# Moving GpSimd's first three sums of w times v between the folds of q, splitting one eviction, and deferring one table wait

## What was changed

GpSimd's fold of q is cut in two functions: the first two of its four operations (`halve_q`), which read xt, and the last two (`fold_q`), which read their results. The three first sums of w times v now stand between the two; the three late sums stay behind. VectorE makes the folds of step 0 in the old order. ScalarE evicts the first high part of w in two pieces with a count of their own (`w_hi_made` now counts three a step), and TensorE's matmuls that use it go by that piece first. TensorE's wait for the 16-bit table moves from ahead of step 0 to step 1, where the table is first read.

```diff
--- before.py
+++ after.py
@@ -441,7 +441,8 @@
 
                     for y in range(2):
                         to = (mine, other)[y]
-                        pe.wait_ge(w_hi_made, 2 * c + y + 1)
+                        if y == 1:
+                            pe.wait_ge(w_hi_made, 3 * c + 3)
                         for half in range(2):
                             if y == 0 and c + 1 < STEPS:
                                 pe.wait_ge(q_used, 2 * (c + 1) + half + 1)
@@ -449,8 +450,10 @@
                                 pe.wait_ge(term_made, 12 * c)
                             else:
                                 pe.wait_ge(w_lo_made, 2 * c + half + 1)
-                            for row in range(2):
-                                for j in range(2):
+                            for j in range(2):
+                                if y == 0 and half == 0:
+                                    pe.wait_ge(w_hi_made, 3 * c + j + 1)
+                                for row in range(2):
                                     for h in range(2):
                                         pe.matmul(pair(to, half)[:, row, :], w_tab[:, h, 2 * half + row, j, :],
                                                   wt16[:, 0, 2 * y + j, :], start=(j == 0 and h == 0), stop=False)
@@ -501,12 +504,13 @@
                 v_spectra(0, 0, X(0))
                 q_spectra(0, X(0))
                 pe.wait_ge(table_loaded, 16)
-                pe.wait_ge(table16_loaded, 16)
 
                 def step(i, par, phase):
                     mine, other = X(par), X(1 - par)
                     if i >= 1:
                         turn_w(i - 1, other)
+                        if i == 1:
+                            pe.wait_ge(table16_loaded, 16)
                         w_spectra(i - 1, mine, other)
                     if i < STEPS:
                         correlate(i, mine)
@@ -550,10 +554,11 @@
                 def copy_w(c, four):
                     if c >= 1:
                         act.wait_ge(wspec_made, 4 * c)
-                    for y in range(2):
-                        act.wait_ge(w_turned, 2 * c + y + 1)
-                        act.activation(wt16[:, 0, 2 * y:2 * y + 2, :], pair(four, y), ACT.Copy,
-                                       scale=UP).then_inc(w_hi_made, 1)
+                    act.wait_ge(w_turned, 2 * c + 1)
+                    for j in range(2):
+                        act.activation(wt16[:, 0, j, :], pair(four, 0)[:, j, :], ACT.Copy, scale=UP).then_inc(w_hi_made, 1)
+                    act.wait_ge(w_turned, 2 * c + 2)
+                    act.activation(wt16[:, 0, 2:4, :], pair(four, 1), ACT.Copy, scale=UP).then_inc(w_hi_made, 1)
 
                 def copy_odd(i, four):
                     if i >= 1:
@@ -704,7 +709,7 @@
                     if c >= 1:
                         dve.wait_ge(wspec_made, 4 * c)
                     for y in range(2):
-                        dve.wait_ge(w_hi_made, 2 * c + y + 1)
+                        dve.wait_ge(w_hi_made, 3 * c + 2 + y)
                         dve.scalar_tensor_tensor(out=wt16[:, 1, 2 * y:2 * y + 2, :], in0=pair(four, y), scalar=UP,
                                                  in1=wt16[:, 0, 2 * y:2 * y + 2, :], op0=ALU.mult, op1=ALU.subtract)\
                             .then_inc(w_lo_made, 1)
@@ -861,17 +866,23 @@
                 turned = bank[7][:, 0:8].rearrange("p (s w h) -> p s w h", s=2, w=2)
                 dve.tensor_copy(ln1_scale[:, :].rearrange("p (s h) -> p s h", s=2), turned[:, :, 0, :])
                 dve.tensor_copy(ln1_bias[:, :].rearrange("p (s h) -> p s h", s=2), turned[:, :, 1, :]).then_inc(ln1_ready, 1)
+                halve_q(dve, 0)
                 fold_q(dve, 0)
                 dve.wait_ge(gates_ready, 1)
                 steps(dve, step)
 
-            def fold_q(eng, i):
+            def halve_q(eng, i):
 
                 if i >= 1:
-                    eng.wait_ge(q_made, 2 * i)
+                    eng.wait_ge(q_folded, 4 * i)
                 eng.wait_ge(x_normed, 4 * (i + 1))
                 eng.tensor_tensor(qf[:, 0:2, :], xt[:, 0:4:2, :], xt[:, 1:4:2, :], ALU.add).then_inc(q_folded, 1)
                 eng.tensor_tensor(qf[:, 2:4, :], xt[:, 0:4:2, :], xt[:, 1:4:2, :], ALU.subtract).then_inc(q_folded, 1)
+
+            def fold_q(eng, i):
+
+                if i >= 1:
+                    eng.wait_ge(q_made, 2 * i)
                 eng.wait_ge(q_folded, 4 * i + 2)
                 eng.tensor_tensor(q_sym[:, 0:2, :], qf[:, 0:4:2, :], qf[:, 1:4:2, :], ALU.add).then_inc(q_folded, 1)
                 eng.tensor_tensor(q_sym[:, 2:4, :], qf[:, 0:4:2, :], qf[:, 1:4:2, :], ALU.subtract).then_inc(q_folded, 1)
@@ -897,13 +908,12 @@
                     pool.tensor_tensor(prod_a[:, 0:2, :], prod_a[:, 0:2, :], prod_b[:, 0:2, :], ALU.add)\
                         .then_inc(prod_made, 1)
 
-                def sum_wv(c):
+                def sum_wv(c, first, last):
                     o0r, o0i, o1r, o1i = spec_o[:, 0, 0:2, :], spec_o[:, 0, 2:4, :], spec_o[:, 1, 0:2, :], spec_o[:, 1, 2:4, :]
                     t, late = [term[:, n] for n in range(4)], [pair(prod_b, n) for n in range(2)]
                     todo = [(o0r, ALU.add, t[2], 5, 0), (o0i, ALU.subtract, t[0], 6, 0), (o1r, ALU.add, t[3], 7, 0),
                             (o0r, ALU.add, late[0], 9, 1), (o0r, ALU.add, t[2], 11, 4), (o0i, ALU.add, late[1], 12, 2)]
-
-                    for to, sign, buffer, made, own in todo if c + 1 < STEPS else todo[0:3]:
+                    for to, sign, buffer, made, own in todo[first:last]:
                         pool.wait_ge(term_made, 12 * c + made)
                         if own:
                             pool.wait_ge(term_added, 6 * c + own)
@@ -940,9 +950,14 @@
                     if i == 0:
                         join_v(1)
                     if i + 1 < STEPS:
+                        halve_q(pool, i + 1)
+                    if i >= 1:
+                        sum_wv(i - 1, 0, 3)
+                    if i + 1 < STEPS:
                         fold_q(pool, i + 1)
-                    if i >= 1:
-                        sum_wv(i - 1)
+
+                    if 1 <= i < STEPS:
+                        sum_wv(i - 1, 3, 6)
 
                 steps(pool, step)
```

## The program it belongs to

```python
def _autocorrelation(Q, K, V):            # 8 heads of 256 columns; K = V = ctx
    qf = jnp.fft.fft(q, axis=2)
    kf = jnp.fft.fft(k, axis=2)
    corr = jnp.fft.ifft(qf * jnp.conj(kf), axis=2).real
    topk = int(C * np.log(L))
    w, idx = jax.lax.top_k(corr.transpose(0, 1, 3, 2), topk)
    w = jax.nn.softmax(w, axis=-1)
    pos = jnp.arange(L)[:, None]
    out = jnp.zeros_like(v)
    for i in range(topk):
        g = jnp.minimum(idx[:, :, None, :, i] + pos, L - 1)
        out = out + w[:, :, None, :, i] * jnp.take_along_axis(v, g, axis=2)
...
x = x + jnp.tanh(g_xattn[0]) * _autocorrelation(_layernorm(x), ctx, ctx)
x = x + jnp.tanh(g_ffn[0]) * ffn(_layernorm(x))     # base linear layer plus gated experts
```

## Baseline

| | before |
|---|---|
| median of 3 runs | 2975.56 us (2974.8 to 2982.65) |
| time of the profiled execution | 2978.79 us |
| span of the profiled execution | 2977.0 us |
| busy: PE, DVE, ACT, POOL | 2821.0 (95%), 1553.0 (52%), 1088.2 (37%), 1662.5 (56%) us |
| granted TensorE clock, mean | 0.989 |

### Its profile

How to read it: one execution, slowest core, us unless ns; L and a number is a source line. 1 busy time by engine, 2 the same in 40 slices (tenths; PEclk the granted TensorE clock), 3 DMA queues, 4 the chain that set the end, 5 groups by cost and what they waited for, 6 DMA issues and landing times.

```text
span 2977.0 us, 36063 instructions
## 1 busy us (share of the span) xinstructions
PE 2821.0 (95%) x12932; PEld 1423.0 (48%) x12932; DVE 1553.0 (52%) x2646; ACT 1088.2 (37%) x1771; POOL 1662.5 (56%) x606
## 2 busy tenths in 40 slices
PE   4899999999999999997899999999999999999999
PEld 2445455444554454554544444444444444444444
DVE  3999999999999899997421212212121211212121
ACT  3665666665666665444421211112121111112120
POOL 4788888888988888881244333342433334243430
PEclk8999999999999999998999999999999999999999
DMA  7355655555545454444655445454455545444541
GB/s 191 96 121 132 144 129 134 124 128 132 135 122 133 116 133 114 108 134 165 225 189 154 156 156 155 155 155 155 150 155 160 155 155 155 155 143 160 162 128 43
DMA packets 276396, 425.06 MB, mean 143 GB/s; under 512 B 168047, under 2 KB 168623, under 8 KB 248885
## 3 DMA queue, kind: packets, MB, share of 16 engines
q1 hardware_dynamic: 257218, 288.98, 36.7%
q10 hardware_dynamic: 19068, 134.73, 13.3%
HBM read 256.79 MB, written 134.32 MB: 131 GB/s over the span
## 4 chain that ended last, share of the span: by engine, by line
PE 48%; POOL 23%; DVE 18%; issue 6%; DMA 3%; ACT 1%; DVEq 0%; ACTq 0%; SPq 0%; POOLq 0%
PE bank L1135 41%; DVE top L772 3%; POOL spec_o L910 2%; DVE top L781 2%; POOL rows_mem L873 2%; POOL parts_mem L876 2%; POOL rows_mem L874 2%; POOL parts_mem L877 2%; DVE rows_mem L1333 2%; POOL rows_mem L884 2%; POOL v_odd L890 2%; POOL rows_mem L885 2%; DVE corr_mem L790 2%; POOL rows_mem L892 2%; POOL prods L897 1%
## 5 line engine op out<-in xcount | busy, mean ns | idle before, releaser
L1326 DVE TENSOR_TENSOR hwt_lo<-bank,hwt_hi 128x128 f16<-128x128 f32 x32 | 9.3, 292 | 1073.0 <-ACT hwt_hi L1216 1073.0
L1358 POOL TENSOR_TENSOR rows_mem<-norm,rows_mem 128x2048 f16<-128x2048 f32 x31 | 126.1, 4068 | 697.2 <-ACT rows_mem L1197 697.2
L1135 PE MATMUL bank<-w_hi,rows_mem 128*128 128x512 f16 x2048 | 489.3, 379 | 3.8 <-DVE rows_mem L1333 3.8
L1135 PE MATMUL bank<-w_hi,parts_mem 128*128 128x512 f16 x2048 | 489.1, 379 | 3.6 <-DVE rows_mem L1333 3.6
L1216 ACT ACTIVATE hwt_hi<-bank 128x128 f16<-128x128 f32 x32 | 8.9, 278 | 931.8 <-PE bank L1143 906.6
L1135 PEld LDWEIGHTS bank<-w_hi,rows_mem 128*128 128x128 f16 x2048 | 200.6, 98 | 251.3 <-DVE rows_mem L1333 13.7
L1135 PEld LDWEIGHTS bank<-w_hi,parts_mem 128*128 128x128 f16 x2048 | 200.2, 98 | 250.8 <-DVE rows_mem L1333 12.8
L910 POOL TENSOR_TENSOR spec_o<-spec_o,term 128x1024 f32<-128x1024 f32 x127 | 296.7, 2360 | 31.5 <-DVE term L726 27.1
L1135 PE MATMUL bank<-w_lo,rows_mem 128*128 128x512 f16 x1024 | 262.8, 379 | 0.0
L1135 PE MATMUL bank<-w_lo,parts_mem 128*128 128x512 f16 x1024 | 262.8, 379 | 0.0
L491 PE MATMUL bank<-spec_o,table 128*128 128x512 f32 x512 | 251.2, 614 | 9.9 <-POOL spec_o L910 5.9
(11 more groups left out here) (203 smaller groups left out, 5169.8 us busy)
## 6 DMA issues: line engine op xcount, KB each, us to landing
parts_behind<-parts_mem SPq DMA_DIRECT2D x256, 128.0 KB
parts_ahead<-parts_mem SPq DMA_DIRECT2D x128, 256.0 KB
rows_mem<-x_scratch SPq DMA_DIRECT2D x32, 1024.0 KB, 4.8
rows_mem<-parts_behind ACTq DMA_DIRECT2D x32, 1024.0 KB, 5.8
out_dram<-rows_mem SPq DMA_DIRECT2D x32, 1024.0 KB, 3.9
norm<-in_x_dram ACTq DMA_DIRECT2D x31, 1024.0 KB, 5.8
x_scratch<-norm ACTq DMA_DIRECT2D x31, 1024.0 KB, 4.9
rows_mem<-parts_ahead ACTq DMA_DIRECT2D x30, 1024.0 KB, 6.0
```

What stands on the lines that cost most here:

```text
L1135: mm = pe.matmul(dense[o][:, :], nt(par, part)[:, k, :], w[:, k, o * 512:(o + 1) * 512], start=(k == 0 and n == 0), stop=False)
L1358: pool.tensor_tensor(norm_lo, norm[:, :], norm_hi, ALU.subtract).then_inc(norm_lo_made, 1)
```

## Forecast, written ahead of the run

The prediction took VectorE and TensorE, running nearly without a break in the attention loop, to bound the kernel. 40 + 3 + 6 = 49 us off 2975.6 us gave 2927 us, range 2912 to 2945 us.

## Timing with the edit

Run time went down by 2.2%.

| | before | after |
|---|---|---|
| median | 2979.11 us of 4 runs (2974.8 to 2982.68) | 2913.38 us of 4 runs (2910.58 to 2914.73) |
| ratio after to before | | 0.9778, 95% interval 0.9765 to 0.9792 |
| span of the profiled execution | 2977.0 us | 2910.3 us |

What follows compares the result with a forecast made beforehand.

Steps and rivals of the forecast that it cites:

- the two terms of the loop: In the attention loop: 40 us from VectorE's wait for GpSimd's first sum and 3 us from the eviction in two pieces.
- The order: In the attention loop, GpSimd's first sum ahead of two folds ends VectorE's stop at L743; 40 us of 46.1 us gained.
- The eviction in two pieces: In the attention loop, TensorE starts sooner after ScalarE, but VectorE still needs both pieces; 3 us of 14.6 us waiting.
- The table: At the start, the correlation stops waiting for the table, needs GpSimd's sum instead, and starts about 6 us sooner.
- The way to a slower kernel: Loop folds use up 9 us, TensorE waits 2 us a step for q: about 2990 us; chance of slower 0.03.

## Afterwards

### Why the prediction came out as it did

The main cause of the measured 65.7 us is that VectorE's product into `term[:, 2]` no longer waits for GpSimd's first sum, 46.1 us over 23 steps before and none after. Moving the sums alone brought 47.9 us (2977.24 to 2929.33 us), and leaving them where they were while the product wrote another buffer brought 48.0 us. Of the rest, the later wait for the table brought 7.2 us on top of the new order, and the eviction in two pieces 8.7 us on top of both. These three differences of medians form one chain from the kernel before to the changed one, so that they come to 63.9 us is no test of them.

The prediction was faster by 49 us, 2927 us with a range of 2912 to 2945 us; 2913.38 us lies inside by 1.4 us. The wait that it named is the one that went away, but the sum missed by 13.6 us: the two terms of the loop were too small, and only the width of the range kept the time inside. That is luck as far as the size goes.

- **The order, forecast 40 us, measured 47.9.** The step that failed was that of VectorE's 46.1 us TensorE's own loop would let through only about what TensorE itself waited, 37.6 us. TensorE did not set the step; the ring through GpSimd and VectorE did. In one step of before, GpSimd took 23.8 us from its release by VectorE's selection to the end of the first sum, and VectorE 16.6 us from the product that had waited to the next release, 40.4 us together. TensorE's stop at L399, its wait for the bank that VectorE frees, is not on that ring, and with the ring cut VectorE got its whole wait back: with the new order alone the 31 steps took 1220.6 us instead of 1270.4, 49.8 us less, of which 46.1 us are this wait and the rest smaller waits of VectorE. So VectorE's own wait was the better forecast.

Even as TensorE's own loss 37.6 us was too little, as some 10 us more stood in its busy time. The groups of instructions of before, between 84.5 and 1354.9 us, with busy us, mean ns of one | idle us before them:

```profile
L399 PE MATMUL bank<-rows_mem,table 128*128 128x512 f32 x60 | 36.3, 690 | 37.6 <-DVE prods L747 37.6
L400 PE MATMUL bank<-rows_mem,table 128*128 128x512 f32 x60 | 35.2, 673 | 0.0
L405 PE MATMUL bank<-rows_mem,table 128*128 128x512 f32 x60 | 33.6, 643 | 0.0
```

The same groups of after, between 76.5 and 1289.1 us:

```profile
L399 PE MATMUL bank<-rows_mem,table 128*128 128x512 f32 x60 | 33.8, 645 | 0.0
L400 PE MATMUL bank<-rows_mem,table 128*128 128x512 f32 x60 | 30.6, 592 | 0.0
L405 PE MATMUL bank<-rows_mem,table 128*128 128x512 f32 x60 | 31.1, 600 | 0.0
```

The same matmuls took 36.3 + 35.2 + 33.6 - 33.8 - 30.6 - 31.1 = 9.6 us less. The timeline of before shows where: in six of the seven steps in which VectorE's wait was longest. Here it was 2.87 us, and TensorE stood 2.50 us:

```profile
689.86 1.46 PE L399 MATMUL bank<-rows_mem,table 128*128 128x512 f32 x2 [2.50 <-DVE prods L747]
691.11 1.91 PE L400 MATMUL bank<-rows_mem,table 128*128 128x512 f32 x2
```

The windows of the same stretch (window, its length, PE busy and matmuls, granted clock as a share of full speed, DMA share, GB/s):

```profile
687.00:689.00 2.00, 0.37 (x2) 1.00 0.63 162
689.00:691.00 2.00, 1.14 (x2) 0.88 0.79 168
691.00:693.00 2.00, 2.00 (x4) 0.50 0.69 132
693.00:695.00 2.00, 2.00 (x5) 0.77 0.53 189
```

Behind the stop the granted clock fell from 2.4 to 1.2 GHz, and the pair of matmuls at L400 took 1.91 us. In the step shown of after it takes 1.02 us:

```profile
732.00 1.02 PE L400 MATMUL bank<-rows_mem,table 128*128 128x512 f32 x2
```

In the loops of after and of the kernel with the new order alone, no step has such slow matmuls of the transform of v. The Trainium skill, "TensorE: Matmul & The Clock Gate", section "HAM oscillation — how this bites in real kernels", says that a TensorE which waits between bursts of matmuls can be set back to the lower clock and pay the warm-up again each time; this trace agrees in six of seven such steps, with 0.50 granted behind the 2.50 us stop shown.

The time at the lower clock was not what the order gave back, though. The seventh of these steps had the same stop and kept the full clock:

```profile
197.45 1.12 PE L399 MATMUL bank<-rows_mem,table 128*128 128x512 f32 x2 [2.50 <-DVE prods L747]
198.41 1.02 PE L400 MATMUL bank<-rows_mem,table 128*128 128x512 f32 x2
```

From reciprocal to reciprocal this step and the one behind it took 82.31 us together. With the slow matmuls the same two steps took 82.28 to 82.62 us, 0.5 us more in all six cases together. In the step behind the seventh TensorE stopped 0.60 us at L399, and behind each of the six not at all: the slow matmuls filled time in which TensorE would have waited.

- **The eviction in two pieces, forecast 3 us, measured 8.7.** The term looked at the wrong wait, TensorE's 14.6 us for ScalarE. That VectorE needs both pieces for the low part of w was right: its wait there stayed at 23 us. But the matmuls start sooner by the first piece, so the first transform of w ends sooner, and VectorE's next wait, for that transform, fell from 13.2 to 1.7 us. The row was among VectorE's waits before and was not in the sum. The forecast also added this term to the order as if each would bring it alone. Alone in the kernel before, the two pieces brought nothing (ratio 0.9998, interval 0.9988 to 1.0008), because that kernel's step was set by the ring through GpSimd and VectorE's wait for the sum grew from 46.1 to 52.9 us. With the ring gone, taking the two pieces back cost 8.7 us by the medians of two comparisons, and 8.1 us between the first and last reciprocal of the two traces.

ScalarE pays little for the second piece. The evictions of before (L555) and of after (L559, L561):

```profile
L555 ACT ACTIVATE wt<-bank 128x1024 f16<-128x1024 f32 x64 | 62.0, 1020 | 7.5 <-PE bank L427 7.5
```

```profile
L559 ACT ACTIVATE wt<-bank 128x512 f16<-128x512 f32 x64 | 34.7, 593 | 7.2 <-PE bank L427 7.2
L561 ACT ACTIVATE wt<-bank 128x1024 f16<-128x1024 f32 x32 | 32.9, 1029 | 0.0
```

The first half is there after 593 ns instead of 1020, and both halves together cost 34.7 + 32.9 - 62.0 = 5.6 us more of ScalarE in the whole kernel. The Trainium skill, "ScalarE: Activation LUTs", section "What ACT_TABLE_LOAD costs", gives 186 ns + 0.833 ns per element for such an operation, by which an estimate is 612 ns for 512 elements; the trace agrees within 20 ns.

- **The table, forecast 6 us, measured about 5 to 7.** The forecast was that the first correlation, no longer held back by the 16-bit table, would wait for GpSimd's sum instead, and it does. It started at 53.61 us instead of 60.66, and ran 8.83 us instead of 9.73. The size is known only so far: the first selection ends 8.0 us sooner in the changed kernel, of which the new order alone gave 1.4 us, and adding the later wait alone to the new order moved it by 5.4 us and the median by 7.2 us.

- **The way to a slower kernel did not come.** It needed the moved folds to use up about 9 us ahead of TensorE's transform of q. In the step shown 7.7 us were left, and the sums between the folds found their terms ready; TensorE's waits at that transform are 0.2 us in all in the loop of after.

### What to carry to other kernels

Draw the ring that sets the step, engine by engine, and look for gaps in it: here 23.8 us of GpSimd and 16.6 us of VectorE made 40.4 us, with 23.5 and 16.3 us of them busy. From that it was expected, before the parts of the change were run alone, that the order would give back the whole wait and the eviction, which is not on the ring, nothing by itself, and so it came out (47.9 us, and a ratio of 0.9998). What lies off the ring gets its worth only when the ring is cut, so effects of two parts of a change are not to be added from waits of the kernel before without asking which loop comes next. Where a producer's order and a consumer's buffer meet in one wait, either can be changed: earlier sums and another buffer were worth the same here.

### What was not expected of the hardware

A stop of 2.50 us on TensorE, in a loop in which it is busy for 95% of the time, was followed by the lower clock in six of seven steps: in the one shown 0.50 was granted between 691 and 693 us, and a pair of matmuls took 1.91 us instead of 1.02 us. The steps just before it, with stops of 1.56 and 1.40 us, kept the full clock and 1.02 us. The length of the stop alone does not decide it. The seventh stop of 2.50 us, at 197 us, was not followed by the lower clock, and in the kernel before with only the eviction in two pieces, three of the eleven stops of 1.68 to 1.73 us were (behind the one that ended at 317.95 us the pair at L399 took 2.07 us, and 0.50 was granted between 319 and 321 us). What decided between them was not tested.

Time at the lower clock stands in the busy time of the page, and the mean clock of the whole run shows little of it (0.989 before, 0.994 after). Here it cost the loop next to nothing, as the step lengths show.
